# Moving one code pass and the key stacks in the DMA queue, and the scalings and a key norm on GpSimd

### What is the reference?

```python
# cross-attention: x 128x512, context 12544x512, 16 heads of 32
q = rms_norm(linear(x, q_w, q_b), norm_q_w).reshape(B, L, NH, HD)
k = rms_norm(linear(ctx_txt, k_w, k_b), norm_k_w).reshape(B, -1, NH, HD)
v = linear(ctx_txt, v_w, v_b).reshape(B, -1, NH, HD)
...                      # the same for the first 257 rows, with k_img and v_img
out = (attention(q, k, v) + attention(q, k_img, v_img)).reshape(B, L, DIM)
x = x + linear(out, o_w, o_b)
# self-attention: each weight is 512x2048 or 2048x512
w = codes * jnp.repeat(scales, 32, axis=0)
...
```

### What was edited?

In the queue the third code pass of a step (`k = 1`) goes ahead of the next context load and of half 0 of the stack, so that half 0 and the half 1 of the following step are neighbours in the queue and the three passes of a step follow one another. On GpSimd the first scaling of a step moves from behind `split_first(0)` to between `split(0, 4)` and `fourth_sum(0)`, the second from ahead of `split(0, 6)` to behind it, the third from behind `split(1, 3)` to ahead of it; each works on one tile further than before, in the other of the two code buffers, to match the order of the passes. The diff's context lines show the last key norm (`key_norm(s, 3, 1)`), which stands between the first and the second sum of the second pair as it did. Nothing is added or left out.

```diff
--- before.py
+++ after.py
@@ -417,6 +417,7 @@
                 if s > 0:
                     pass_codes(s - 1, 2, (s - 1) % UNROLL, loop)
                 pass_codes(s, 0, m, loop)
+                pass_codes(s, 1, m, loop)
                 if s == 0:
                     load_next(s)
                     eng.wait_ge(e_klo, GT)
@@ -428,7 +429,6 @@
                     if score:
                         eng.wait_ge(e_qk, s * NH - NH // 2)
                     stack(0, False)
-                pass_codes(s, 1, m, loop)
 
             steps(eng, step)
 
@@ -643,7 +643,6 @@
                     key_norm(s, 1, 1)
                 if strass:
                     split_first(0)
-                scale_codes((s - 1) * W_STEP - (W_FIRST * W_STEP - 1), m % 2, loop)
                 if cur:
                     key_norm(s, 2, 1)
                 if strass:
@@ -651,8 +650,9 @@
                     split(0, 3, sum_x[:, :, :], 0)
                     third_sum(0)
                     split(0, 4, sum_x[:, :, :], 3)
+                scale_codes(s * W_STEP - (W_FIRST * W_STEP + 1), (m + 1) % 2, loop)
+                if strass:
                     fourth_sum(0)
-                if strass:
                     split(0, 5, sum_y[:, :, :], 4)
                 if nxt:
                     first_sum(1)
@@ -660,9 +660,9 @@
                     key_norm(s, 3, 1)
                 if nxt:
                     second_sum(1)
-                scale_codes(s * W_STEP - (W_FIRST * W_STEP + 1), (m + 1) % 2, loop)
                 if strass:
                     split(0, 6, quarter(0, 1, 1), 0)
+                scale_codes(s * W_STEP - W_FIRST * W_STEP, m % 2, loop)
                 if nxt:
                     split_first(1)
                     if s > 0:
@@ -671,9 +671,9 @@
                         last_weight_sum()
                 if nxt:
                     split(1, 2, sum_y[:, :, :], 2)
+                scale_codes(s * W_STEP - (W_FIRST * W_STEP - 1), (m + 1) % 2, loop)
+                if nxt:
                     split(1, 3, sum_x[:, :, :], 0)
-                scale_codes(s * W_STEP - W_FIRST * W_STEP, m % 2, loop)
-                if nxt:
                     third_sum(1)
                     split(1, 4, sum_x[:, :, :], 3)
                     fourth_sum(1)
```

### Where does the old version spend its time?

The page is one execution under the profiler, slowest core; times in us unless marked ns, Lnnn a source line. Parts: engine busy times, 40 slices in busy tenths (PEclk is TensorE's granted clock), DMA queues, the critical chain, the costliest instruction groups (busy, mean ns, idle before and its releaser), DMA issues.

```text
span 1194.9 us, 26319 instructions
## 1 busy us (share of the span) xinstructions
PE 1154.2 (97%) x8794; PEld 949.6 (79%) x8794; DVE 969.5 (81%) x1601; ACT 871.1 (73%) x1890; POOL 758.2 (63%) x1064
## 2 busy tenths in 40 slices
PE   6999999999999999999999999999999879899998
PEld 4777888888888788888888888888888658588886
DVE  4687888788888788888878888888887868499997
ACT  5577777777777777777777777777778747388885
POOL 7997788788888788878888888888883200000000
PEclk9999999999999999999999999999999979899999
DMA  7135686666866668666677666776655899579990
GB/s 261 35 95 129 171 210 165 168 175 171 218 168 168 167 162 221 172 176 169 178 191 179 178 173 176 179 204 171 173 150 135 251 393 398 211 272 368 360 367 15
DMA packets 129327, 236.72 MB, mean 198 GB/s; under 512 B 15014, under 2 KB 42150, under 8 KB 128812
## 3 DMA queue, kind: packets, MB, share of 16 engines
q1 hardware_dynamic: 129196, 235.05, 67.2%
HBM read 140.87 MB, written 17.04 MB: 132 GB/s over the span
## 4 chain that ended last, share of the span: by engine, by line
PE 74%; SPq 12%; DMA 4%; DVE 3%; issue 2%; POOL 2%; ACT 1%; ACTq 0%; DVEq 0%; POOLq 0%
PE ps L1657 29%; PE ps L1521 15%; SPq L361 11%; PE ps L1684 6%; PE ps L1714 5%; DMA k_stack<-kt_hi 3%; PE ps L1916 3%; PE ps L1919 3%; PE ps L1922 3%; DMA wo<-o_wt 1%; PE ps L1937 1%; PE ps L1945 1%; PE ps L1941 1%; PE ps L1893 1%; PE ps L1829 1%
## 5 line engine op out<-in xcount | busy, mean ns | idle before, releaser
L1657 PE MATMUL ps<-w_text,cx_blocks 128*128 128x512 f32 x1974 | 487.9, 394 | 0.5 <-ACT v_first L827 0.5
L1657 PEld LDWEIGHTS ps<-w_text,cx_blocks 128*128 128x128 f32 x1974 | 366.8, 188 | 86.8 <-issue 9.8
L873 ACT ACTIVATE p<-ps,small 128x512 f32<-128x512 f32 (+2 forms) x400 | 272.5, 684 | 106.9 <-DVE small L1234 101.0
L1232 DVE TENSOR_REDUCE small<-ps 128x1 f32<-128x512 f32 (+2 forms) x384 | 258.7, 674 | 57.3 <-PE ps L1684 56.8
L1521 PE MATMUL ps<-ident,p 128*128 128x128 f32 x1584 | 210.3, 273 | 13.2 <-ACT p L873 9.8
L1521 PEld LDWEIGHTS ps<-ident,p 128*128 128x128 f32 x1584 | 183.8, 140 | 45.9 <-ACT p L873 13.6
L851 ACT ACTIVATE pt<-ps 128x512 f32<-128x512 f32 (+1 forms) x294 | 163.3, 591 | 24.4 <-PE ps L1521 24.3
L632 POOL TENSOR_TENSOR cx_blocks<-cx_sum,small 128x256 fp32r<-128x256 f32 x188 | 119.7, 636 | 86.4 <-PE ps L1657 74.4
L634 POOL TENSOR_TENSOR cx_blocks<-cx_sum,cx_blocks 128x256 fp32r<-128x256 f32 x188 | 141.6, 753 | 14.7
L1234 DVE TENSOR_TENSOR small<-small 128x1 f32<-128x1 f32 x384 | 139.2, 363 | 13.2
L1684 PE MATMUL ps<-k_stack,q_stack 96*128 96x512 f32 (+1 forms) x400 | 142.3, 436 | 0.1
(11 more groups left out here) (259 smaller groups left out, 1940.3 us busy)
## 6 DMA issues: line engine op xcount, KB each, us to landing
expert<-experts SPq DMA_DIRECT2D x34, 1536.0 KB, 9.1
k_stack<-kt_hi SPq DMA_DIRECT2D x384, 128.0 KB, 2.6
cx<-ctx_t SPq DMA_DIRECT2D x48, 512.0 KB, 4.9
k_stack<-kt_lo SPq DMA_DIRECT2D x192, 128.0 KB, 2.7
codes<-codes SPq DMA_DIRECT2D x64, 256.0 KB, 3.5
code_scale<-code_scales SPq DMA_DIRECT2D x64, 256.0 KB, 4.8
scaled<-codes SPq DMA_DIRECT2D x64, 256.0 KB, 2.6
weight_q<-scaled SPq DMA_DIRECT2D x1, 4096.0 KB, 15.0
```

Source lines behind the costliest of these rows:

```text
L873: eng.activation(pb[:, lo:hi], score_bank(s, h)[:, lo:hi], exp, bias=(ngm if g == NG - 1 else nm[1 - par])[:, col:col + 1], accum_out=ls[1 ...
L1232: eng.tensor_reduce(ngm[:, h:h + 1], score_bank(s, h)[:, lo:hi], AX.X, ALU.max, negate=True).then_inc(e_gm, 1)
L1657: last = eng.matmul(ps_a[(p + i + 1) % 2][:, :], blk[:, i, a, c * P:(c + 1) * P], w_t[:, i, w, c * D:(c + 1) * D], start=(i in FRESH and c ...
```

### How long did it take before?

| what | before |
| --- | --- |
| time, median of 3 (lowest, highest) | 1195.2 us (1193.57, 1197.23) |
| the profiled execution: time, span | 1196.65 us, 1194.9 us |
| PE (TensorE matmul) busy | 1154.2 us, 97% |
| DVE (VectorE) busy | 969.5 us, 81% |
| ACT (ScalarE) busy | 871.1 us, 73% |
| POOL (GpSimd) busy | 758.2 us, 63% |
| granted TensorE clock, mean | 0.99 |
| chain that ended last: PE, SPq | 74%, 12% |

### What did the forecast say?

TensorE was taken to bound the block loop, waiting at most 8.5 us for ScalarE's exponentials; about two thirds of that, 5.5 us, was to come back: 1195.2 - 5.5 = 1189.7, say 1190 us, range 1184 to 1197.

### Did it help?

The kernel now needs 1.0% less time.

The changed kernel takes 1185.51 us (median of 4, 1183.79 to 1186.66) against 1196.22 us before (median of 4). The ratio on record is 0.9896, with a 95% interval of 0.9872 to 0.9919; the two medians by themselves give 0.991. So it is 1.0% faster: 10.7 us by the medians, 12.4 us by the ratio, about twice the 5.5 us that were forecast.

The account below looks back on a forecast made before the run.

Parts of the forecast that it names:

- the 5.5 us that were forecast: Whole kernel: about two thirds of TensorE's at most 8.5 us of waiting comes back, 1195.2 - 5.5 = 1189.7 us.
- the pass's 1.61 us: Queue, between the stack halves: with the code pass gone, half 1 goes out 534.93 - 533.32 = 1.61 us earlier.
- the exact remainder: ScalarE's wait before the first high key tile: about 0.2 of the 1.78 us a block is left.
- at most 8.5 us: TensorE, 100 to 930 us: the price is only its standing still for ScalarE's exponentials, 8.5 us in 10 stalls.
- only two thirds of it: TensorE's stalls: about two thirds of the 8.5 us comes back, 5.5 us, since some comes from late maxima.
- maxima that VectorE delivers late: TensorE's stalls: some of the 8.5 us comes from late maxima, so only about two thirds was counted as gain.
- the road from the tile to TensorE: First high key tile: ScalarE works in order, so its exponentials for TensorE queue behind the wait for the stack transfers.
- GpSimd's new order would be absorbed: GpSimd: it waits 73.3 us, 77 times, for TensorE to free blocks, so nothing on TensorE pays for its new order.
- the queue free 1.7 us ahead of the stack's first half: Queue ahead of half 0: after 1.61 us of pass and 0.39 of key load it is free at 523.96.
- The case that ends slower: Three chained passes outrun the 1.7 us, holding half 0 back 1 us in 23 blocks: about 1213 us; slower, chance 0.12.

### Why the direction was right and the size was half

The forecast was 1190 us, 5.5 us less than before; the kernel takes 1185.5 us, 10.7 us less by the medians, and over the 22 steady blocks of the profile 12.4 us less.

**The main cause.** TensorE's work on a block of context rows bounds the loop, and once a block it could be held up: ScalarE may write a block's first high key tile only when 24 transfers, the two halves of the key stack, have read the old one, and its exponentials, for which TensorE waits, stand behind that wait. In the one queue that issues all transfers, a code pass (three transfers) stood between the halves. It held the second half back, and with it the key tile: ScalarE waited 41.0 us for it before and 4.3 us after. Without the pass the 24 transfers are issued in 16.5 us in place of 18.4 and have landed after 18.4 in place of 20.8, ScalarE reaches its exponentials and VectorE its low key tiles in time, and TensorE's block falls from 36.99 us to 36.43. With three filler transfers put back between the halves of the changed kernel, GpSimd left as changed, the kernel took 1199.0 us, all of the gain lost (ratio 1.0004, 0.9985 to 1.0024); with one it took 1188.4, with six 1260.3 us. With only the scalings on GpSimd moved to their new places, the old queue kept, it took 1201.2 us, slightly slower than before. So the gain is the queue's.

**That the pass's 1.61 us would come off ScalarE's wait: right, the exact remainder by luck.** The wait of 1.78 us a block less 1.61 was to leave 0.2; the profile after shows 4.3 us over some 23 blocks, 0.19 each. But they stand in six waits, 0.7 us on average, and the other blocks have none, and the landing of the stack came forward by 2.4 us and not by 1.61: 1.9 by the issues, of which the pass is 1.61, and the rest by a shorter way from the last issue to its landing.

**That TensorE could give back at most 8.5 us: the step that failed.** The forecast took as its ceiling the idle time in front of TensorE's transposes in the list of waits, 8.5 us. The block, from one value product to that of the next, was the thing to measure: it took 36.99 us on average, while undisturbed blocks in the same trace took 36.41, and 0.58 times 22 is 12.8 us. The change won 12.4 of them. The waits show less because part of a stall is recorded as busy: each of the eleven blocks that stalled was longer by 0.28 to 0.38 us than its idle time accounts for, 3.6 us in all. In the one shown, the eight transposes behind the gap and the scores after them took 1.65 us in place of about 1.34. In the 22 blocks 805.2 of 813.8 us counted as busy before, 801.4 of 801.4 after. A row of the same list was nearer: the weight loads of the same transposes waited 11.3 us for the exponentials before, and 0.8 us after.

The Trainium skill, in Perfetto Trace Analysis, section Identifying the Most-Contended Engine, says that the busy share of matmuls is not a good measure of how close a kernel is to roofline, because pipelined instructions look smaller in the trace, and points to the busy time of the weight loads (and to the FLOPs done) in its place. This trace agrees that the matmul row misleads, though here it showed too much busy time and not too little. The weight loads were busy 676.85 us before and 677.31 after, so their idle time fell by 136.95 - 124.09 = 12.9 us, close to the 12.4 us won, where the matmuls' idle time fell by 8.6. Their idle time by itself is no price ahead of time, for 124 us of it remain.

**That only two thirds of it would come back: wrong too.** The forecast put a third of the 8.5 us down to maxima that VectorE delivers late, and left it standing. All of the stall stood in the slot (two heads' work) behind the first key tile, 5.11 us on average before and 4.54 after, which is 12.5 us over 22 blocks, and all of it went. But the road from the tile to TensorE was told too narrowly: it was said to run only over the exponentials behind the wait on ScalarE. With one exponential moved ahead of that wait in the kernel before, it took 1192.7 us, 5 of the 12 us, and TensorE then waited 5.9 us for VectorE's low key tile. Each road alone stalls TensorE.

**That GpSimd's new order would be absorbed and the queue free 1.7 us ahead of the stack's first half: right, with thin margins.** The forecast read this off one block; that block's timeline after shows 1.6 us, the mean is 1.45 against 3.25 before, and single blocks have only 0.3. With the second scaling 3.1 us later the kernel took 1249.1 us; with the first scaling at its old place it took 1261.8 us, because GpSimd then waited 155.1 us for codes still on their way; and with the queue's order changed but GpSimd's work left as it was, it took 1405.8 us. GpSimd's move brings nothing by itself, but without it the queue's move is a loss. The place of the second scaling alone does not matter when it is moved the other way: back ahead of the last split, the time was 1184.3 us.

**What was rightly left small.** The case that ends slower, the stack's first half held back by three chained passes, was priced at 1 us a block and about 1213 us. It did not come about; the runs show that it would have, at another place of a single scaling, and then at 1249.1 us. A term that the forecast lacked adds to the price there: with TensorE idling, its granted clock fell from 0.99 to 0.975.

What stays open: why the new places on GpSimd with the old queue cost 5 us (ratio 1.0046, 1.0026 to 1.0067). ScalarE's wait for the stack was 51.7 us in that run, 10.7 more than before, and the stack's last landing came 0.3 us later in each block, but what made it later was not isolated.

### What carries over to other kernels?

Price a stall by the period of the loop, the mean against the shortest in the same trace (36.99 against 36.41 us, 12.8 us over 22 blocks), and not by the idle time in front of the matmuls, which here showed 8.6 of the 12.4 us that were won. It is a ceiling, and holds for one cause only where the trace puts all long blocks down to it. In an in-order queue, place whatever waits for another engine ahead of, not inside, the group of transfers whose end releases the next round, and move the work it waits for along with it; then measure the room left in front of that group, for beyond it the price jumps (1.6 us of room here, and 3.1 us of lateness made 1249.1 us of 1184.3). Once the loop is at the bound of the busiest engine (36.4 us a block), more room buys nothing.

### What did the runs show of the hardware?

Issuing is what fills the queue: a stack transfer of 128 KB holds it for about 0.6 us at the median, and 24 of them for 16.5 us of a 36.4 us block, while one lands 2.5 us after its issue at the median. The Trainium skill, in DMA: Bandwidth & Descriptors, section Issuing engines are not separate DMA queues, calls the time that a sequencer takes to initiate a transfer usually small against the transfer itself. For one transfer this trace agrees, 0.6 against 2.5 us; but the issues follow one another while the transfers overlap, and before the change their sum, 18.4 us with the pass, was the greater part of the 20.8 us from the first issue to the last landing, which ScalarE waited for.

A late transfer for TensorE costs more than its lateness when TensorE idles long: with 5.95 us of idling in front of the scores, the twelve matmuls behind them took 4.38 us where they take 2.9 us elsewhere in that trace. From 457.5 to 464.0 us, around them, the granted clock was 0.59, mostly its lower level of 1.2 GHz, and its mean over the run with only the queue changed was 0.92 against 0.99. With six fillers between the halves it was 0.969, with the second scaling 3.1 us later 0.975. In the kernels before and after, where TensorE never stood idle for more than 1.5 us at a time in the 22 blocks, it stayed at 1.00.

With three fillers of the same bytes a block the kernel took 1199.0 us when they stood in one place of the queue and 1209.1 us in another, so their place matters. What the bytes cost by themselves is not shown: with the fillers a stack transfer landed about 3.4 us after its issue at the median in place of 2.5, but without any fillers, with GpSimd's new places alone, it was 3.3 us.
